# Queries and keys of two windows at a time as split products, values one step later, and both ends of an attention and expert kernel rearranged

### What does this kernel compute?

```python
q = (x @ wq.T + bq).reshape(B, S, H, D)
k = (x @ wk.T + bk).reshape(B, S, H, D)
v = (x @ wv.T + bv).reshape(B, S, H, D)
loc = jnp.einsum('bnihd,bnjhd->bnihj', qw, kw) * scale
...
attn = jax.nn.softmax(scores, axis=-1)
out = jnp.einsum('bihj,bjhd->bihd', attn, v).reshape(B, S, HID)
return out @ wo.T + bo
...
top1 = jnp.argmax(xt @ Wg.T, axis=-1)
xhat = (xt - mu) * jax.lax.rsqrt(var + LN_EPS)
h = jax.nn.gelu((xhat * s_e + b_e) @ w1 + bb1, approximate=False)
out = h @ w2 + bb2                      # of the chosen expert alone
...
x = _layernorm(x + attention(x)); x = _layernorm(x + experts(x))
```

### Which lines change?

Queries and keys are made in every second step, for two windows, as split products in fp32r: 24 matmuls of 256 columns in place of 2 x 8 fp32 matmuls of 128 columns. x is loaded and turned two windows at a time; its high part is taken by ScalarE, its low part by VectorE in place of GpSimd, and the wide fp32 copy of the turned x is gone. The values of two windows are made in the step in between, ahead of the turned scores. In the prologue wq and wk are split too, the scores and row maxima of window 0 move ahead of the first step, and the product for the expert bias b1 moves to the last attention steps. The split of the second expert bias moves from step 31 to steps 2 and 3, the low part of the first group's rows from VectorE to GpSimd, the first group's first layer one step earlier, and the 28 small steps of the last windows' layer-norm factors from groups 0 and 1 to group 1.

```diff
                 if ahead:
-                    need(pool, turned_scores_in_psum, t - 1)
                     q_low(t + AHEAD, (s + AHEAD) % SLOTS)
+                if not steady and t == NW - 1:
+                    for pair in range(2):
+                        take_low(0, 0, pair)
...
+            for i in (WQ, WK, WV):
+                w_low(i)
             q_low(0, 0)
-            x_low(1, 1)
             q_low(1, 1)
...
                     last = act.activation(k_part[0][:, s, c, :], bank[:, c * P:(c + 1) * P], ACT.Identity, bias=bk_col[:, c:c + 1])
                 return last
 
-            def query_high(s):
-
-                return copy(q_part[0][:, s], qf[:])
-
-            def turned_x(w, p):
-                act.wait_ge(xT_in_psum, w + 1)
-                need(act, v_in_psum, w)
-                copy(xT[:, p, :, :].rearrange("p c n -> p (c n)"), ps_xq[:, 0:HID]).then_inc(xT_ready, 1)
-                copy(x_part[0][:].rearrange("p c n -> p (c n)"), ps_xq[:, 0:HID]).then_inc(x_high_ready, 1)
+            def turned_x(w):
+
+                act.wait_ge(xT_in_psum, w // 2 + 1)
+                need(act, v_in_psum, w // 2)
+                copy(x_part[0][:].rearrange("p c w n -> p (c w n)"), ps_xq).then_inc(x_high_ready, 1)
 
             def keys_of(w, s):
-                need(act, turned_scores_in_psum, w - 3)
-                act.wait_ge(k_in_psum, w + 1)
-                key_high(s, ps_kv).then_inc(k_high_ready, 1)
+
+                need(act, turned_scores_in_psum, w - 2)
+                act.wait_ge(k_in_psum, w // 2 + 1)
+                for c in range(KC):
+                    last = act.activation(k_part[0][:, s:s + 2, c, :], ps_kv[:, c * 2 * P:(c + 1) * 2 * P].rearrange("p (w n) -> p w n", w=2),
+                                          ACT.Identity, bias=bk_col[:, c:c + 1])
+                last.then_inc(k_high_ready, 1)
 
             def values_of(w, s):
...
-                if ahead:
-                    turned_x(t + AHEAD, p)
+                if ahead and p == 0:
+                    turned_x(t + AHEAD)
...
 
-            def queries(c, bank):
-
-                return dve.scalar_tensor_tensor(qf[:, c, :, :], bank[:, c * P:(c + 1) * P].unsqueeze(1).broadcast_to([P, 2, P]),
-                                                bq_col[:, c:c + 1], q_scale[:], ALU.add, ALU.mult)
...
+            dve.wait_ge(scores_in_psum, 1)
+            dve.tensor_reduce(row_max[:], ps_all, op=ALU.max, axis=AX.X).then_inc(max_ready, 1)
             dve.wait_ge(g_bound, 1)
...
-            queries_of(1)
-            keys_of(1, 1)
             dve.wait_ge(bias_in_psum, 1)
             dve.wait_ge(ld_bo, 16)
-            dve.wait_ge(b1_in_psum, 1)
-            for k in range(EPC):
-                part = slice(k * EH, (k + 1) * EH)
-                last = dve.tensor_tensor(b1s[part, :], ps[part, 7, HID + k:HID + EPC * FC:EPC], b1[part, :], ALU.add)
-            last.then_inc(ffn_w_ready, 1)
...
+                if ahead and p == 0:
+                    low_of_x(t + AHEAD)
                 if older:
...
-                if ahead:
+                if ahead and p == 0:
                     queries_of(t + AHEAD)
-                    keys_of(t + AHEAD, (s + AHEAD) % SLOTS)
...
+                if ahead and p == 0:
+                    keys_of(t + AHEAD, (s + AHEAD) % SLOTS)
...
-                if not steady and t == NW - 1:
-                    stack_second_bias()
+                if not steady and t in (2, 3):
+                    stack_second_bias(t - 2)
...
                 if not steady and t == NW - 1:
                     for k in range(ROUTE_STEPS):
                         route(k, 0)
-                    for pair in range(2):
-                        half = slice(pair * 2 * P, (pair + 1) * 2 * P)
-                        dve.tensor_tensor(xh_part[1][:, 0, :, half], xhT[:, 0, :, half], xh_part[0][:, 0, :, half].bitcast(fp32),
-                                          ALU.subtract).then_inc(low_ready, 1)
+                if not steady and t == NW:
+                    dve.wait_ge(b1_in_psum, 1)
+                    for k in range(EPC):
+                        part = slice(k * EH, (k + 1) * EH)
+                        last = dve.tensor_tensor(b1s[part, :], ps[part, 5, k:EPC * FC:EPC], b1[part, :], ALU.add)
+                    last.then_inc(ffn_w_ready, 1)
...
-                        k = FC * n + c
-                        factors(EARLY, NW, min(4 * k, FACTOR_STEPS), min(4 * k + 4, FACTOR_STEPS))
+                    if not steady and n == 1:
+
+                        factors(EARLY, NW, c * 7, min(c * 7 + 7, FACTOR_STEPS))
...
...
                     last = nc.tensor.transpose(ps_pv[:, u * P:(u + 1) * P], pvT[:, u * P:(u + 1) * P], ident[:])
                 return last
 
-            def turn_x(w, p):
-                need(pe, qf_ready, w)
-                pe.wait_ge(xs_ready[p], 16 * (w // 2 + 1))
+            def turn_x(w):
+
+                need(pe, qf_ready, w // 2)
+                pe.wait_ge(xs_ready, 16 * (w // 2 + 1))
                 for c in range(KC):
-                    last = nc.tensor.transpose(ps_xq[:, c * P:(c + 1) * P], xs[:, p, c * P:(c + 1) * P], ident[:])
+                    for k in range(2):
+                        last = nc.tensor.transpose(ps_xq[:, (2 * c + k) * P:(2 * c + k + 1) * P], xs[:, k, c * P:(c + 1) * P], ident[:])
                 last.then_inc(xT_in_psum, 1)
 
-            def queries_of(w, p):
-                pe.wait_ge(xT_ready, w + 1)
-                pe.wait_ge(x_high_ready, w + 1)
+            def turned_product(bank, i):
+
+                terms = [(a, b, c) for a, b in SPLIT for c in range(KC)]
                 for o in range(KC):
-                    last = product(ps_xq[:, HID + o * P:HID + (o + 1) * P], lambda c: wT[:, WQ, c, o * P:(o + 1) * P],
-                                   lambda c: xT[:, p, c, :])
-                last.then_inc(q_in_psum, 1)
-
-            def keys_of(w, p):
-                need(pe, v_ready, w)
-                for o in range(KC):
-                    last = product(ps_kv[:, o * P:(o + 1) * P], lambda c: wT[:, WK, c, o * P:(o + 1) * P],
-                                   lambda c: xT[:, p, c, :])
-                last.then_inc(k_in_psum, 1)
+                    for j, (a, b, c) in enumerate(terms):
+                        last = mm(bank[:, o * 2 * P:(o + 1) * 2 * P], w_part[i][b][:, c, o * P:(o + 1) * P],
+                                  x_part[a][:, c, :, :].rearrange("p w n -> p (w n)"), start=(j == 0), stop=(j == len(terms) - 1))
+                return last
+
+            def queries_of(w):
+                pe.wait_ge(x_low_ready, w // 2 + 1)
+                if isinstance(w, int) and w == 0:
+                    pe.wait_ge(w_low_ready, 1)
+                turned_product(ps_xq, WQ).then_inc(q_in_psum, 1)
+
+            def keys_of(w):
+                need(pe, v_ready, w // 2)
+                if isinstance(w, int) and w == 0:
+                    pe.wait_ge(w_low_ready, 2)
+                turned_product(ps_kv, WK).then_inc(k_in_psum, 1)
 
             def values_of(w):
-                pe.wait_ge(k_ready, w + 1)
-                pe.wait_ge(x_low_ready, w + 1)
-                split_product(ps_kv[:, HID:2 * HID], x_part, wv_part).then_inc(v_in_psum, 1)
+                pe.wait_ge(k_ready, w // 2 + 1)
+                if isinstance(w, int) and w == 0:
+                    pe.wait_ge(w_low_ready, 3)
+                for k in range(2):
+                    last = split_product(ps_kv[:, k * HID:(k + 1) * HID], [part[:, :, k, :] for part in x_part], w_part[WV])
+                last.then_inc(v_in_psum, 1)
 
             def turn_rows(n, pair):
 
-                if isinstance(n, int) and n == 1 and pair == 0:
+                if isinstance(n, int) and n == 1:
+                    pe.wait_ge(ffn_w_ready, 1) if pair else pe.wait_ge(ohT_ready, 1)
+                if isinstance(n, int) and n == 2 and pair == 0:
                     pe.wait_ge(residual_ready, NW)
-                need(pe, xhT_ready, 2 * n + pair if not isinstance(n, int) or n > 0 else 0)
+                need(pe, xhT_ready, 2 * n + pair if not isinstance(n, int) or n > 1 else 0)
                 pe.wait_ge(xh_ready, 4 * n + 2 * pair + 2)
                 for j in range(2):
                     for k in range(KC):
...
             def values_of_rest():
                 pe.wait_ge(x_rest_ready, 1)
                 for c in range(KC):
-                    last = mm(ps_rao[0:2 * NW, P:P + HID], x_rest[:, c, :], wT[:, WV, c, :], start=(c == 0), stop=(c == KC - 1))
+                    last = mm(ps_rao[0:2 * NW, P:P + HID], x_rest[:, c, :], wT[WV][:, c, :], start=(c == 0), stop=(c == KC - 1))
                 last.then_inc(v_rest_in_psum, 1)
 
...
-                    pe.wait_ge(v_ready, t - 1)
+                    pe.wait_ge(v_ready, (t - 2) // 2 + 1)
                     pe.wait_ge(boundsT_ready, upto(t))
```

(160 more changed lines are left out.)

125 lines of the change are left out of this document (43 added, 82 removed).

### What did one profiled run look like?

The page is one execution under the profiler, slowest core; times in us unless marked ns, Lnnn a source line. Parts: engine busy times, 40 slices in busy tenths (PEclk is TensorE's granted clock), DMA queues, the critical chain, the costliest instruction groups (busy, mean ns, idle before and its releaser), DMA issues.

```text
span 477.2 us, 15499 instructions
## 1 busy us (share of the span) xinstructions
PE 432.4 (91%) x6027; PEld 367.1 (77%) x6039; DVE 330.8 (69%) x824; ACT 243.2 (51%) x533; POOL 237.8 (50%) x327
## 2 busy tenths in 40 slices
PE   5889999999999999999999999876769998999981
PEld 4766788888888888888888888764447887877871
DVE  5872655766666656656658877574478888899776
ACT  2414465565565564564665655762634564544320
POOL 3341246456456465465465565434423575477441
PEclk9969999999999999999999999995989999999997
DMA  8820643000000000000000000100000011011112
GB/s 244 251 75 16 202 125 124 12 15 22 11 12 22 11 11 22 11 17 16 11 22 14 12 14 3 46 3 2 1 0 1 2 46 44 0 44 44 45 46 88
DMA packets 21962, 20.37 MB, mean 43 GB/s; under 512 B 3373, under 2 KB 21922, under 8 KB 21922
## 3 DMA queue, kind: packets, MB, share of 16 engines
q1 hardware_dynamic: 17684, 15.60, 10.7%
q10 hardware_dynamic: 4238, 4.22, 2.8%
HBM read 15.41 MB, written 4.41 MB: 42 GB/s over the span
## 4 chain that ended last, share of the span: by engine, by line
PE 77%; DVE 14%; issue 5%; ACT 2%; POOL 0%; DVEq 0%; POOLq 0%; ACTq 0%
PE ps L1305 19%; PE ps L1336 10%; PE ps L1623 8%; PE ps L1463 7%; PE ps L1359 7%; PE ps L1345 6%; PE ps L1327 5%; PE ps L1365 4%; PE ps L1546 3%; PE ps L1350 2%; PE ps L1372 1%; PE ps L1435 1%; DVE hm_part L1255 1%; DVE yvar L1226 1%; DVE row_max_t L1114 1%
## 5 line engine op out<-in xcount | busy, mean ns | idle before, releaser
L1114 DVE TENSOR_REDUCE row_max_t<-ps 128x16 f32<-128x2048 f32 x32 | 73.3, 2291 | 64.0 <-PE ps L1336 63.8
L828 ACT ACTIVATE probs<-ps 128x1024 f32<-128x1024 f32 x64 | 62.2, 1024 | 26.1 <-PE ps L1350 26.1
L1305 PE MATMUL ps<-xT,wT 128*128 128x128 f32 x512 | 65.5, 281 | 1.3 <-ACT x_part L683 1.3
L1305 PEld LDWEIGHTS ps<-xT,wT 128*128 128x128 f32 x512 | 59.6, 191 | 8.1 <-issue 6.6
L595 POOL TENSOR_TENSOR attn_t<-num_t,rden_t 128x256 f32<-128x256 f32 x32 | 20.0, 624 | 83.0 <-DVE rden_t L1141 83.0
L1623 PE MATMUL ps<-w_part,hm_part 128*128 128x256 f32 x384 | 54.7, 291 | 3.8 <-DVE hm_part L1255 3.3
L1463 PE MATMUL ps<-xh_parts,w_part 128*128 128x512 f32 x192 | 55.2, 425 | 0.0
L1336 PE MATMUL ps<-k_part,q_part 32*128 32x128 f32 x1584 | 52.8, 278 | 1.9 <-issue 1.0
L1336 PEld LDWEIGHTS ps<-k_part,q_part 32*128 32x128 f32 x1584 | 48.2, 190 | 8.0 <-issue 6.9
L1623 PEld LDWEIGHTS ps<-w_part,hm_part 128*128 128x128 f32 x384 | 48.4, 191 | 6.6 <-DVE hm_part L1255 3.9
L558 POOL TENSOR_TENSOR q_part<-qf,q_part 128x512 fp32r<-128x512 f32 x32 | 41.4, 1293 | 21.8 <-ACT q_part L683 21.8
(11 more groups left out here) (214 smaller groups left out, 880.6 us busy)
## 6 DMA issues: line engine op xcount, KB each, us to landing
table<-rest_sums SPq DMA_DIRECT2D x4, 1088.0 KB, 5.8
xs<-in_L_attn_x_dram SPq DMA_DIRECT2D x32, 128.0 KB, 2.0
rows<-in_L_attn_x_dram ACTq DMA_DIRECT2D x4, 1024.0 KB, 6.5
out_dram<-yout SPq DMA_DIRECT2D x7, 512.0 KB, 2.8
w<-in_L_ffn_W_dram SPq DMA_DIRECT2D x2, 256.0 KB, 8.6
w<-in_L_ffn_W_dram SPq DMA_DIRECT2D x1, 512.0 KB, 3.8
out_dram<-yout SPq DMA_DIRECT2D x2, 256.0 KB, 2.1
w_raw<-in_L_attn_wq_dram SPq DMA_DIRECT2D x1, 256.0 KB, 2.9
```

Of the source, the lines that this page charges most:

```text
L828: act.activation(probs[:, 2 * h:2 * h + 2, :], ps[:, 2 * h:2 * h + 2, :], ACT.Exp).then_inc(probs_ready, 1)
L1114: dve.tensor_reduce(row_max[:], ps_all, op=ALU.max, axis=AX.X).then_inc(max_ready, 1)
L1305: last = mm(out, lhsT(c), rhs(c), start=(c == 0), stop=(c == KC - 1))
```

### What were the times without the change?

| | kernel before |
|---|---|
| median of 3 runs | 476.64 us |
| profiled execution, its own time | 478.67 us |
| its span in the profile | 477.2 us |
| TensorE matmul busy (PE) | 432.4 us, 91% |
| TensorE weight load busy (PEld) | 367.1 us, 77% |
| VectorE busy (DVE) | 330.8 us, 69% |
| ScalarE busy (ACT) | 243.2 us, 51% |
| GpSimd busy (POOL) | 237.8 us, 50% |
| chain that ended last | PE 77%, DVE 14%, issue 5%, ACT 2% |
| granted TensorE clock, mean | 0.968 |

### What was expected?

The prediction took TensorE's nearly gapless matmuls to set the pace in the attention steps. It summed 476.6 + 2 (middle) - 5 (prologue) - 10 (end of the attention) to about 463.5 us, range 455 to 472.

### Faster or slower?

Slower: a run takes 2.0% more time than it did.

| | before | changed |
|---|---|---|
| median, 10 runs each | 476.22 us (472.08 to 479.02) | 486.61 us (482.85 to 488.48) |
| ratio to the kernel before, 95% interval | 1 | 1.0205 (1.016 to 1.025) |
| profiled execution's span | 477.2 us | 481.2 us |
| mean granted clock of it | 0.968 | 0.975 |
| TensorE matmul busy | 432.4 us, 91% | 419.9 us, 87% |

The change made the kernel 2% slower, although TensorE was busy for 12.5 us less. The two profiled executions lie 4.0 us apart, less than the medians: that of the changed kernel is one of its shortest, that of the kernel before one of its longest. So the traces tell where time went, and the medians how much it was in all.

What follows compares the result with a forecast made beforehand.

Steps and rivals of the forecast that it cites:

- Queries and keys save TensorE time: Attention steps: 24 split matmuls cost about 2.8 us against 3.96 us per two windows, saving 1.1 to 1.2 us per pair.
- The values, moved ahead of the turned scores, are paid in full in the odd step: Odd attention step: values leave the wait for the attention output and cost 1.4 us, while that wait stays, now empty.
- the whole middle: All attention steps between the ends: between 1 us faster and 5 us slower, taken as 2 us slower.
- Prologue, about 5 us: Before the steps: first scores no longer wait for the second window's products; 5 us gained, less delay from splitting wq and wk.
- The end of the attention, about 10 us: Boundary to the experts: bias, low parts and factors leave, first-layer work fills the waits; about 10 us gained.
- The second bias: Last attention steps: its 4.2 us on VectorE, on the chain, goes.
- the 2 us allowed for: Expert group 1: of 4.7 us of layer-norm factor steps leaving group 0, some 2 us come back here.
- the strongest way to the other side: Empty wait costs over 0.5 us per pair, prologue gains nothing, factors delay group 1; then about 478 us.

### Why was the prediction wrong?

**Main cause.** A pair of attention steps went from 17.70 to 18.41 us, 10.3 us over 14.5 pairs, because the change put all queries and keys (24 split matmuls, 3.07 us) on the path of the even step, where they are more than the wait there can hide. Two chains of other engines bound each step: the row maxima on VectorE (2.29 us behind the scores) and the division of the sums on VectorE and GpSimd (2.41 us from the turned sums to the transposed attention output). TensorE's work is free inside them and paid outside. With the very same matmuls, but the queries in the even step, the keys in the odd step, and the values inside the wait for the attention output, a pair took 17.31 us and the kernel 464.7 us, 2.1% faster than before the change (ratio 0.9786, 0.9734 to 0.9839). Placement alone decides between 2% slower and 2% faster.

**Queries and keys save TensorE time: right, but over-sized.** The forecast took 0.71 us for six split matmuls, so 2.8 us for 24, a saving of 1.1 to 1.2 us per pair against 3.96 us. They took 3.07 us, 0.128 us each, and saved 0.89 us. The weight loads lie close to that pace: twelve were busy for 1.50 us, 0.125 us each. The Trainium skill, "TensorE: Matmul & The Clock Gate", section "Back-to-back issue gap", gives 256/2.4 plus 2.5, an estimate of about 109 ns, for an isolated matmul of 256 columns, and says that in a stream of loads and matmuls both set the spacing. The trace, with its 125 and 128 ns, fits the second part and is above the first figure; the measured 128 ns decides.

**The values, moved ahead of the turned scores, are paid in full in the odd step: the step that failed.** The forecast added up TensorE's work over the pair, 1.1 to 1.2 us saved and 1.4 us paid, so that a pair grew by about 0.25 us; over 14.5 pairs that would be 3.6 us, and it took 2 us for the whole middle. As a sum this has the right sign and two wrong sizes: 0.89 us saved and, with their start, 1.63 us of values make +0.74 us, and 0.71 us was measured. As a cause it fails. With the values alone put back into the wait for the attention output the kernel took 490.0 us, no better (ratio 1.0309 against 1.0205), and a pair 18.63 us: TensorE then waited 22.9 us for the row maxima in the odd steps. With two of three terms of the values left out the pair still took 18.30 us. So in the odd step these matmuls are nearly free where they are. With two of three terms of queries and keys left out it took 16.88 us: 1.53 of 2.0 us came out. What the forecast left out is the first wait of each step: with less for TensorE to do in it, the stretch from the scores to the turned scores still took 4.0 us (3.97 to 4.03 in the three runs), because the turned scores wait for the row maxima. The values just fill that time in the odd step, at 4.14 us; the 24 matmuls overrun it by 1.5 us in the even step, where the same stretch took 5.57 us. The range for the middle ended at 5 us; it was 13.0 us, of which 2.7 us is a stretch at half clock.

**Prologue, about 5 us: 2.5 us, and most of that is the clock.** The scores of step 1 start 2.5 us earlier. But in the trace of the kernel before, the scores of window 0 took 2.83 us and the 32 matmuls that sum the windows' rows 6.12 us, at granted clocks of 0.50 and 0.59; in the changed kernel they took 1.56 and 3.64 us at 1.00. The changed kernel lost 1.5 us in the same way, with the 24 matmuls of step 0 in 4.63 us against 3.13 us at 1.00. That leaves, as an estimate from these durations, about 2.2 of the 2.5 us to the clock. Step 0's queries and keys, now behind the low part of x on VectorE, kept TensorE waiting for 3.6 us.

**The end of the attention, about 10 us: 7.2 us, about 2 of them the clock.** The second bias left the chain, as forecast. But the low parts of the first expert group, 1.2 us on VectorE before and moved to GpSimd, stood in its queue ahead of the products that the sums wait for, and put 2.49 us on the chain. At half clock the kernel before took 1.91, 1.12 and 1.71 us for three groups of matmuls on this chain that take 1.01, 0.59 and 0.87 us at 1.00, 2.3 us more in all; the first expert layer lost about the same to the clock in both kernels. The rest of the span, where the layer-norm factors now all stand in group 1, is 0.6 us longer, less than the 2 us allowed for; what the factors cost by themselves was not tested.

**Not foreseen: a stretch at half clock, the 1.2 GHz level.** At 61 to 68 us the granted clock was 0.5 to 0.6 behind 3 us in which TensorE was busy for 1.80 us, and that step took 11.5 us in place of 8.8. The traces of the four variants of the changed kernel have such stretches between 49 and 83 us too, about 3 to 10 us in all, the fastest ones included; that of the kernel before has none between 38 and 323 us. So it seems to come with the change, but what brings it on stays open.

**What no trace shows.** The forecast lay 23.1 us below the median. The two traces lie 4.0 us apart where it expected 13 us the other way, which is 17 us; the other 6 us are in executions without a trace. The trace of the kernel before has a mean granted clock of 0.968, against 0.972 to 0.978 in seven others, 0.9 to 5.4 us shorter in span. That of the changed kernel has 0.975; six others of it, with spans 3.6 to 5.5 us longer, had 0.966 to 0.973, but two more, 1.8 and 2.9 us longer, had 0.980 and 0.976. So the clock is probably a part of it, and not all. The outcome that the forecast named as the strongest way to the other side (a loss of over 0.5 us per pair and no gain in the prologue, about 478 us) came nearest, for another reason than the one it gave.

### What carries over to other kernels?

Find for each step of a pipeline the waits that other engines set, and count an operation's cost only for what stands outside them; then spread batched work so that every step's waits have something in them. Doing two steps' work in one step saves instructions but turns a steady filler into a spike and a hole. Batch the work, and issue its parts in different steps.

### What did the runs show of the hardware?

A stream of fp32r matmuls of 256 columns, each with its own 128x128 weights, ran at 0.128 us per matmul, with the loads at 0.125 us each: so close that the loads may set the pace there, which was not tested. With 512 columns, in the experts' first layer, six took 1.40 us, 0.233 us each. In one trace a stretch of 3 us with TensorE busy for 1.80 us was followed by the 1.2 GHz level for about 7 us, in the middle of dense work. The same 32 matmuls of 512 columns took 3.64 us at a granted clock of 1.00 and 6.12 us at a mean of 0.59.
